# Order of two groups of transfers on the sync queue in a cross-attention and mixture-of-experts kernel

**Trace summary.** How to read it: one execution, slowest core, us unless ns; L and a number is a source line. 1 busy time by engine, 2 the same in 40 slices (tenths; PEclk the granted TensorE clock), 3 DMA queues, 4 the chain that set the end, 5 groups by cost and what they waited for, 6 DMA issues and landing times. The chain is left out here.

```text
span 1340.6 us, 34774 instructions
## 1 busy us (share of the span) xinstructions
PE 1227.4 (92%) x10195; PEld 1018.4 (76%) x10195; DVE 754.0 (56%) x2355; ACT 667.6 (50%) x1636; POOL 718.9 (54%) x1201
## 2 busy tenths in 40 slices
PE   3689999999999999999999984999999999999997
PEld 2467777777777777777777753889988888888887
DVE  3468888989898988989898883111111111111111
ACT  4267666676767667676666651332322233223222
POOL 4236666676766666666767334344444444444443
PEclk9899999999999999999999985999999999999999
DMA  4646555565646565665656363999999999999993
GB/s 117 144 106 168 153 167 157 155 175 148 176 138 174 147 170 148 168 162 155 175 141 161 110 226 122 291 321 327 324 322 317 337 310 333 313 323 319 318 315 66
DMA packets 271070, 281.49 MB, mean 210 GB/s; under 512 B 17200, under 2 KB 256432, under 8 KB 271024
## 3 DMA queue, kind: packets, MB, share of 16 engines
q1 hardware_dynamic: 258736, 262.04, 65.0%
q0 software_dynamic: 12288, 18.88, 6.4%
HBM read 227.90 MB, written 52.43 MB: 209 GB/s over the span
## 5 line engine op out<-in xcount | busy, mean ns | idle before, releaser
L879 DVE TENSOR_REDUCE mx<-sm_ps 128x2 f32<-128x512 f32 x512 | 340.3, 682 | 64.5 <-PE sm_ps L462 62.0
L754 ACT ACTIVATE prob<-st_ps 128x512 f32<-128x512 f32 x512 | 293.0, 594 | 55.8 <-PE st_ps L472 53.7
L1241 POOL DMA_INDIRECT out<-prob,idx_out x64 | 102.9, 1608 | 236.6 <-DVE gcol L1060 144.4
L462 PE MATMUL sm_ps<-k_stack,q_stack 96*128 96x256 bf16 x1024 | 201.7, 280 | 27.6 <-DMA k_stack<-k_dram 25.6
L472 PE MATMUL st_ps<-q_stack,k_stack 98*128 98x256 bf16 x1024 | 197.1, 274 | 0.5 <-ACT prob L754 0.5
L826 ACT ACTIVATE prob<-st_ps,b1c 128x128 f32<-128x128 f32 x256 | 73.2, 369 | 176.2 <-PE st_ps L675 176.2
L826 ACT ACTIVATE prob<-sm_ps,b1c 128x128 f32<-128x128 f32 x256 | 73.1, 369 | 168.1 <-PE sm_ps L675 168.1
L462 PEld LDWEIGHTS sm_ps<-k_stack,q_stack 96*128 96x128 bf16 x1024 | 81.5, 99 | 80.3 <-issue 44.8
L485 PE MATMUL av_ps<-prob,v_ones 128*32 128x256 f32 x2048 | 139.6, 391 | 0.0
L675 PEld LDWEIGHTS sm_ps<-prob,w1r 128*128 128x128 f32 x1024 | 121.2, 194 | 2.5 <-DVE prob L1052 0.9
L675 PE MATMUL sm_ps<-prob,w1r 128*128 128x128 f32 x1024 | 121.5, 278 | 0.5 <-DVE prob L1052 0.5
(11 more groups left out here) (157 smaller groups left out, 2316.3 us busy)
## 6 DMA issues: line engine op xcount, KB each, us to landing
w1r<-in_L_ffn_w SPq DMA_DIRECT2D x64, 1024.0 KB, 7.9
w2r<-in_L_ffn_w SPq DMA_DIRECT2D x64, 1024.0 KB, 5.7
q_dram<-q_parts SPq DMA_DIRECT2D x32, 384.0 KB, 2.8
k_dram<-k_parts SPq DMA_DIRECT2D x32, 384.0 KB, 3.2
q_stack<-q_dram SPq DMA_DIRECT2D x64, 192.0 KB, 3.5
k_stack<-k_dram SPq DMA_DIRECT2D x64, 192.0 KB, 3.2
rows_dram<-rows SPq DMA_DIRECT2D x32, 320.0 KB, 2.5
xb<-in_x SPq DMA_DIRECT2D x32, 256.0 KB, 3.7
```

Of the source, the lines that this page charges most:

```text
L462: last = mm(sm_ps[h % 2][:, t], q_stack[p][0:ROWS, h, t * P:(t + 1) * P], k_stack[p][0:ROWS, h, :], start=True, stop=True)
L754: nc.scalar.activation(prob[quad % 2][:, s % 4], st_ps[s % 2][:], ACT.Exp, scale=float(HD) ** -0.5).then_inc(prob_s, 1)
L879: v.tensor_reduce(mx[b1_.parity][:, :, s], sm_ps[s % 2][:], AX.X, ALU.max).then_inc(mx_s, 1)
L1241: g.indirect_dma_start(out_rows[:, :], bass.IndirectOffsetOnAxis(ap=idx_out[p][:], axis=0), y[p], None, compute_op=ALU.add).then_inc(y_out ...
```

**Timings so far.**

| | us |
|---|---|
| median of 3 runs | 1345.68 |
| lowest, highest | 1339.83, 1353.41 |
| the profiled execution's own time | 1342.33 |
| its span | 1340.6 |

**Computes.**

```python
def xattn(x, cond):                       # x is layer-normed; 16 heads of 16
    q = (x @ q_w + q_b)                   # -> b h n d
    k, v = split(cond @ kv_w + kv_b)      # -> b h m d
    attn = softmax(einsum('bhnd,bhmd->bhnm', q * scale, k))
    return einsum('bhnm,bhmd->bhnd', attn, v) @ proj_w + proj_b

x = x + xattn(layernorm(x), ctx)
logits = layernorm(x) @ gate_w + gate_b    # 64 experts, the best 3, 128 slots each
y = gelu(buf @ w1 + b1) @ w2 + b2          # per expert; buf gathers its rows
x = x + scatter_add(y * gate)
```

**Patch.** In `iteration` of the sync queue, `load_k(b0, 0)`, which issues the three loads of the first half of k_stack of batch b0, now stands ahead of `load_neg(b1_, 0)`, which issues the two rows of negated maxima of the batch before. Nothing else is changed.

```diff
                 if b0.valid:
                     store_parts(b0, k_dram, k_parts, k1_s, kp_s, k_out)
                     load_q(b0, 0)
+                if b0.valid:
+                    load_k(b0, 0)
                 if b1_.valid:
                     load_neg(b1_, 0)
-                if b0.valid:
-                    load_k(b0, 0)
                 if b3.valid:
                     wait(sp, x1_s, b3.n + 1)
```

**Outcome.** Faster: a run takes 1.3% less time than it did.

| | before | changed |
|---|---|---|
| median, us | 1348.42 (8 runs) | 1328.26 (8 runs) |
| lowest, highest | 1339.28, 1353.41 | 1322.28, 1335.06 |
| the profiled execution's own time | 1342.33 | 1335.06 |
| its span | 1340.6 | 1333.3 |

The ratio is 0.9867, with a 95% interval of 0.984 to 0.9894: 14 to 22 us faster. Beside the kernel before in a later set of runs the same change gave 0.9901 (0.9867 to 0.9935). The two intervals overlap, and the profiled iterations say the same in both.

The account below looks back on a forecast made before the run. The attention stage runs at TensorE's pace, the expert stage is bound by products and weights and unchanged. 0.42 us a batch over 30 batches, taken as 12.7 us, off 1345.7 us gives 1333 us, range 1320 to 1347 us.

Parts of the forecast that it names:

- How much earlier the loads could leave: Sync queue, attention stage: k_stack loads leave 0.6 to 0.8 us earlier, not 1.65, as they need the k_dram store landed.
- The x1 store collides less with the loads: Sync queue: the x1 store behind the k_stack loads leaves about 1 us later and collides less with them.
- xn caps the gain at about 0.4 us: Batch start: GpSimd's xn does not depend on the loads, so transposes L525 come about 0.4 us earlier, hardly more.
- The negated rows arrive just in time: Negated rows leave 2.4 us later; landing in 2 to 2.4 us, they arrive about when TensorE asks for them.
- the other side: Negated rows, last in queue, land after 3.2 us, 0.6 us late: 1364 us; chance of slower by over 1% 0.09.

**Why the prediction was right, and where a step of it missed.**

**The main cause.** With the old order the sync queue issued two small transfers of negated maxima, 1.45 us of its time, ahead of the first-half k_stack loads, and TensorE waited for these loads at the start of each batch, 21.4 us in 30 waits. The loads read from DRAM what a store to k_dram has just written there; times within an iteration are counted from that store. The change let them leave about 0.8 us earlier, the waits fell to 4.9 us in 6, and an iteration of the attention stage fell from 23.08 to 22.68 us. The kernel took 1328.3 us instead of 1348.4 us (ratio 0.9867, and 0.9901 when repeated). In the two profiled executions the experts began 13.3 us earlier. Of the 0.40 us, the earlier loads alone account for about 0.18 us: with one of the two small transfers put back ahead of the loads, these still left as early, and an iteration took 22.90 us. The other 0.22 us came with an operation of GpSimd that now mostly slips in ahead of one of VectorE, so that xn, the layer-normed input that TensorE transposes next, is ready 0.25 us sooner.

**How much earlier the loads could leave.** Predicted: 0.6 to 0.8 us and not the 1.65 us that the negated rows had been ahead of them, because the loads also wait for the store of k_dram, which lands after 3.2 us. Measured: 4.0 us after that store before, 3.2 us with the change (3.1 to 3.4 us), and the queue now waits for the store's landing 32 times, 29.6 us in all, where it had waited twice. With one of the two rows put back ahead of the loads, they left as early (3.28 us), and the ratio was 0.9899. What a queue entry costs the one behind it is only the part that another wait doesn't cover.

**The x1 store collides less with the loads: this step missed.** The store of x1 stands behind these loads in the queue. It did leave later, but it had cost the loads nothing. Issued about 4 us later, with the rest as before, it gave a ratio of 0.9979 (0.9947 to 1.0011) and left 22.8 us of waits. The 192 KB k_stack loads (both halves) land after 3.1 us before and 3.2 us with the change, and after 3.2 us also where the x1 store stood directly behind it.

**xn caps the gain at about 0.4 us: the size came out, in part by luck.** Predicted from one iteration, in which xn was ready 0.46 us ahead of its transposes: they can come about 0.4 us earlier, hardly more, and the batch with them; GpSimd's time for xn was taken as fixed. Measured: 0.40 us less per iteration. But it is made up otherwise. First, with xn at its old time the transposes start 0.12 us after it instead of 0.46 us (medians), 0.34 us earlier, and still the iteration falls only by 0.18 us, to 22.90 us, as the kernel with one row put back shows. Second, xn did not keep its time: in 18 of 22 iterations of the changed kernel it ends 7.7 us after the k_dram store instead of 7.9 us, and only these are down to 22.66 us (median); the four others take 22.87 us.

What holds the iteration at 22.90 us is not the transposes but VectorE, and through it GpSimd. A cast of VectorE (L901), 0.15 us long by itself, ends 0.03 to 0.06 us after an addition of GpSimd (L1137) in all of 22 iterations of the kernel before, and 0.03 to 0.04 us after it in those of the changed one; that addition follows xn in GpSimd's order. So VectorE's remainder of the q parts starts 15.85 us after the k_dram store before, 15.67 us with one row put back, and 15.42 us with the change, and the next k_dram store comes 7.25 us later each time (medians). With one row put back TensorE's q products start 0.37 us earlier than before (after 12.82 us instead of 13.19 us), but the cast ends after 14.00 us in both kernels, and VectorE goes from there to the remainder without a pause; so only 0.18 us of the 0.37 us arrive. With the small operations that scale xn moved into idle time of GpSimd, the addition was over before the cast began, the remainder started after 15.19 us and the iteration fell from 22.68 to 22.48 us, with the transposes only 0.04 us earlier. So the slack of xn at its next reader gave the right size, but the cap works by another path: the traces show it, though no kernel moved the addition without xn.

**The negated rows arrive just in time.** Predicted: landing 2 to 2.4 us after the second row is issued, about when TensorE asks for them. Measured in the changed kernel: the issue of the second row starts at 445.21 us, and L472, the product that reads it, is released at 447.35 us, 2.1 us later.

```profile
445.21 0.64 SPq L351 DMA_DIRECT2D q_stack<-neg  x1
```

Where the rows were issued 0.7 us later, behind the x1 store, most of TensorE's weight loads that waited for them were released 1.8 us after that issue. With the change matmuls waited for the rows 1.3 us in 2 waits, weight loads 3.6 us in 10. How near the other side was, the kernel with the rows 0.7 us later shows: 8.2 us in 21 waits of matmuls, iteration 23.00 us, ratio 0.9957, though of the 0.32 us that it loses only about 0.1 us is this wait; in the rest xn is back at its old time. The Trainium skill, in "DMA: Bandwidth & Descriptors", section "Anatomy of one DMA", puts a fixed cost of about 2.0 us on each transfer, on the path that GpSimd issues; here a 4 KB row on the sync queue shows 1.8 to 2.1 us from the start of its issue to the release of its reader.

**The total.** Predicted: 12.7 us off 1345.7 us, 1333 us (0.42 us in each of 30 batches, which is 12.6 us). The experts began 13.3 us earlier in one profiled execution of the change and 16.5 us earlier in the other. The ratio when repeated, 0.9901, is 13.3 us of 1345.2 us; the first comparison gave 18 us by its ratio, 20 us by the medians. Whether the difference between the two comparisons is more than spread stays open: the stretch from the first expert product to the end was 509.0 us before and 515.0 and 515.5 us in the two profiled executions of the change, so no gain is seen there. Open too is why the change with the x1 store issued later gave only 0.993. The chances were nearly even between a gain of over 1% and one within 1% (0.45 and 0.46), and the measured 1.3% and 1.0% lie on that border.

**What to carry to other kernels.**

Price an entry of an in-order DMA queue by when the next one could have left without it, and look for a second wait (here the landing of a store) that hides part of it. Before taking a wait for the gain, look at what else the waiting engine needs just after it, and how long that has been ready: here xn had been ready for only 0.46 us. Then look at the other engines too: the waits for k_stack fell by 0.55 us per batch (16.5 us in 30) and an iteration by 0.40 us, or by 0.18 us where xn kept its time, as VectorE and GpSimd set when the next store comes. An agreement in size does not show the path; a kernel that undoes one part of the change (here one row put back) helps to find it. A small transfer moved to the end of a queue has to be followed to its reader: with these rows 0.7 us later the ratio was 0.9957 instead of 0.99.

**What the runs showed of the hardware.**

A GpSimd operation that meets VectorE's hot_slot operation (L965) is held up by it. Before, the operation of L1115, first without L965 and then next to it, and that of L1117 without it (starts in us, durations in us):

```profile
427.05 0.19 POOL L1115 TENSOR_SCALAR rstd<-mv 128x2 f32<-128x2 f32 x1
...
429.71 1.01 POOL L1115 TENSOR_SCALAR rstd<-mv 128x2 f32<-128x2 f32 x1
429.71 0.95 DVE L965 TENSOR_TENSOR hot_slot<-pos,iota 128x768 bf16<-128x768 f32 x1
...
430.80 0.70 POOL L1117 TENSOR_TENSOR rstd<-rstd,power 128x2 f32<-128x2 f32 x1
```

In the changed kernel the two meet one operation later:

```profile
444.53 0.19 POOL L1115 TENSOR_SCALAR rstd<-mv 128x2 f32<-128x2 f32 x1
444.55 0.98 DVE L965 TENSOR_TENSOR hot_slot<-pos,iota 128x768 bf16<-128x768 f32 x1
444.81 1.27 POOL L1117 TENSOR_TENSOR rstd<-rstd,power 128x2 f32<-128x2 f32 x1
```

L1115 takes 0.19 us without L965 and 1.01 us beside it, 0.82 us more, and ends 0.06 us after L965. L1117 takes 0.70 us without it and 1.27 us when it starts 0.26 us into it, 0.57 us more; it ends 0.55 us after L965. Started 0.02 us ahead of L965, L1115 keeps its 0.19 us. So about 0.02 us decide which of the two is held up: in the changed kernel mostly L1117 (18 of 22 iterations), in the kernel before L1115 in all of 22, and so in that with one row ahead. The difference, 0.25 us, is the 0.2 to 0.3 us by which xn comes earlier in most iterations of the changed kernel, and 0.22 us is what an iteration of it is shorter than with one row ahead (22.90 us). It fits; the encounter wasn't varied by itself. The Trainium skill, in "GPSIMD Engine Reference", section "Key points", says that GpSimd shares its SBUF interfaces with VectorE and contends with VectorE instructions that have two SBUF inputs; L965 has two (pos and iota), and the trace agrees with 1.01 us against 0.19 us.

It goes the other way round as well. VectorE's cast L901 takes 0.15 us when GpSimd's L1137 (1.28 us) is over, and otherwise ends 0.03 to 0.06 us after it: 0.57 us long in the changed kernel, 0.24 us in the kernel before, where it began later (medians of 22 iterations; the shortest are 0.40 and 0.15 us). VectorE's reduction of the scores (L879) took 0.66 us beside L1137 at 452.29 us and 0.68 us without it.
